# Attention counted and released bank by bank: two heads to a semaphore step instead of four

### What is the reference?

```python
for i in range(DEPTH):                                   # DEPTH = 4, HEADS = 8, hd = 16, NTOK = 197
    y = layernorm(h, ln1_w[i], ln1_b[i])
    qkv = (y @ qkv_w[i] + qkv_b[i]).reshape(B, NTOK, 3, HEADS, hd)
    q, k, v = qkv.transpose(2, 0, 3, 1, 4)
    attn = softmax(einsum('bhnd,bhmd->bhnm', q, k) * hd ** -0.5, axis=-1)
    o = einsum('bhnm,bhmd->bhnd', attn, v).transpose(0, 2, 1, 3).reshape(B, NTOK, DIM)
    h = h + (o @ proj_w[i] + proj_b[i])
    y = layernorm(h, ln2_w[i], ln2_b[i])
    y = gelu(y @ fc1_w[i] + fc1_b[i])
    h = h + (y @ fc2_w[i] + fc2_b[i])
```

### What does the change do?

The four counts of the scores, the maxima, the keys and the exponentials go from 8 to 16 in a pass: each is now raised after a bank (two heads), not after two banks (four heads). TensorE waits for the bank that it is about to overwrite and signals after two heads. VectorE takes the maxima in two reductions of 394 columns, ScalarE the exponentials in two activations of 394 columns. Waits of other ticks on these counts are renumbered. The order of the ticks, the buffers and the arithmetic stay.

```diff
-        PER = {"a_scores": 8, "a_max": 8, "a_keys": 8, "a_exp": 8}
+        PER = {"a_scores": 16, "a_max": 16, "a_keys": 16, "a_exp": 16}
...
-                                done(sp, "a_keys", shift(u, -2), 7)
+                                done(sp, "a_keys", shift(u, -2), 15)
...
                     if name == "scores":
                         if i < 2 and t == 0:
                             pe.wait_ge(s_stacked[par][g], VC(u, NLD))
-                        done(pe, "a_max", u, 2 * i + t - 1)
                         for hh in range(HG):
+                            if hh % 2 == 0:
+                                done(pe, "a_max", u, 2 * (2 * i + t - 1) + hh // 2)
                             last = pe.matmul(ps[0:KT[t], hh // 2, (hh % 2) * NT:(hh % 2 + 1) * NT],
                                              qs[:, HG * g + hh, b * NT + t * P:b * NT + t * P + KT[t]],
                                              ks[:, HG * g + hh, b * NT:(b + 1) * NT], start=True, stop=True)
-                        last.then_inc(sems["a_scores"], 1)
+                            if hh % 2 == 1:
+                                last.then_inc(sems["a_scores"], 1)
...
                     elif name == "keys":
                         if t == 0:
                             done(pe, "a_mrows", u, i)
-                        done(pe, "a_exp", u, 2 * i + t - 1)
                         for hh in range(HG):
+                            if hh % 2 == 0:
+                                done(pe, "a_exp", u, 2 * (2 * i + t - 1) + hh // 2)
                             o = ps[0:KT[t], 2 + hh // 2, (hh % 2) * NT:(hh % 2 + 1) * NT]
                             pe.matmul(o, ks[:, HG * g + hh, b * NT + t * P:b * NT + t * P + KT[t]],
                                       qs[:, HG * g + hh, b * NT:(b + 1) * NT], start=True, stop=False)
                             last = pe.matmul(o, msel[:, hh, 0:KT[t]], mrows[:, ap, 0:NT], start=False, stop=True)
-                        last.then_inc(sems["a_keys"], 1)
+                            if hh % 2 == 1:
+                                last.then_inc(sems["a_keys"], 1)
                     elif name == "values":
-                        done(pe, "a_exp", u, 2 * i + 1)
+                        done(pe, "a_exp", u, 2 * (2 * i + 1) + 1)
...
                     if name == "keys":
-                        done(sc, "a_keys", u, 2 * i + t)
                         done(sc, "a_pv", u, i - 2)
-                        sc.activation(probs[0:KT[t], ap, t].rearrange("p (a b) n -> p a (b n)", a=2),
-                                      ps[0:KT[t], 2:4, 0:2 * NT], ACT.Exp).then_inc(sems["a_exp"], 1)
+                        for j in range(2):
+                            done(sc, "a_keys", u, 2 * (2 * i + t) + j)
+                            sc.activation(probs[0:KT[t], ap, t, 2 * j:2 * j + 2].rearrange("p b n -> p (b n)"),
+                                          ps[0:KT[t], 2 + j, 0:2 * NT], ACT.Exp).then_inc(sems["a_exp"], 1)
...
                     if name == "scores":
-                        done(dve, "a_scores", u, 2 * i + t)
-                        dve.tensor_reduce(negmax[0:KT[t], ap, t], ps[0:KT[t], 0:2, 0:2 * NT].rearrange(
-                            "p a (b n) -> p a b n", b=2), AX.X, ALU.max, negate=True).then_inc(sems["a_max"], 1)
+                        for j in range(2):
+                            done(dve, "a_scores", u, 2 * (2 * i + t) + j)
+                            dve.tensor_reduce(negmax[0:KT[t], ap, t, 2 * j:2 * j + 2], ps[0:KT[t], j, 0:2 * NT].rearrange(
+                                "p (b n) -> p b n", b=2), AX.X, ALU.max, negate=True).then_inc(sems["a_max"], 1)
                     elif name == "max":
-                        done(dve, "a_max", u, 2 * i + 1)
+                        done(dve, "a_max", u, 2 * (2 * i + 1) + 1)
...
-                        done(dve, "a_keys", u, 2 * (i - 2) + 1)
+                        done(dve, "a_keys", u, 2 * (2 * (i - 2) + 1) + 1)
```

### Where does the old version spend its time?

How to read it: one execution, slowest core, us unless ns; L and a number is a source line. 1 busy time by engine, 2 the same in 40 slices (tenths; PEclk the granted TensorE clock), 3 DMA queues, 4 the chain that set the end, 5 groups by cost and what they waited for, 6 DMA issues and landing times. The chain is left out here.

```text
span 6401.7 us, 101417 instructions
## 1 busy us (share of the span) xinstructions
PE 5107.0 (80%) x30082; PEld 2856.0 (45%) x30082; DVE 4691.5 (73%) x8874; ACT 3617.5 (57%) x5729; POOL 1968.3 (31%) x1119
## 2 busy tenths in 40 slices
PE   8978888888888888888888885777677677777776
PEld 2235555555555555555555551333333333333332
DVE  2037666666676676666766664999999999999997
ACT  4546666556666566665666653555555555555554
POOL 0000000000000011000001004666666666666665
PEclk9989999999999999999999996888888888888888
DMA  9953333233333233332333321333223223233332
GB/s 107 110 63 48 45 45 45 46 46 47 46 48 46 43 46 48 47 46 41 46 45 45 46 37 57 104 104 101 102 100 101 98 101 107 98 100 109 104 101 84
DMA packets 354957, 448.73 MB, mean 70 GB/s; under 512 B 45079, under 2 KB 288704, under 8 KB 354848
## 3 DMA queue, kind: packets, MB, share of 16 engines
q1 hardware_dynamic: 354848, 447.41, 36.4%
HBM read 282.94 MB, written 9.38 MB: 46 GB/s over the span
## 5 line engine op out<-in xcount | busy, mean ns | idle before, releaser
L726 ACT ACTIVATE arena<-ps 128x788 f32<-128x788 f32 (+1 forms) x1024 | 843.0, 823 | 1109.0 <-PE ps L643 1107.6
L1143 POOL TENSOR_TENSOR arena<-arena 128x916 f32<-128x916 f32 x512 | 1125.0, 2200 | 732.8 <-DVE arena L1477 564.4
L1381 ACT ACTIVATE ps<-arena 128x456 f32<-128x456 f32 x1024 | 650.1, 641 | 1050.6 <-DVE arena L1477 1049.2
L830 DVE TENSOR_REDUCE arena<-ps 128x4 f32<-128x788 f32 (+1 forms) x1024 | 994.3, 971 | 186.7 <-PE ps L624 177.0
L1477 DVE TENSOR_TENSOR_SCAN arena<-ps,arena 128x458 f32<-128x458 f32 x1024 | 1078.1, 1093 | 50.0 <-DVE arena L1485 40.0
L521 POOL TENSOR_SCALAR arena<-arena 128x788 bf16<-128x788 f32 x128 | 108.5, 847 | 3055.9 <-DVE arena L806 3055.9
L641 PE MATMUL ps<-arena 96*128 96x197 bf16 (+1 forms) x4096 | 827.6, 256 | 22.8 <-issue 7.0
L643 PE MATMUL ps<-arena 128*128 128x197 bf16 (+1 forms) x4096 | 826.2, 255 | 0.0
L624 PE MATMUL ps<-arena 96*128 96x197 bf16 (+1 forms) x4096 | 543.6, 256 | 195.6 <-DVE arena L830 186.5
L1255 PE MATMUL ps<-arena 128*128 128x458 bf16 x1024 | 298.2, 374 | 407.3 <-DVE arena L1485 407.3
L1485 DVE TENSOR_TENSOR arena<-arena,ps 128x916 f32<-128x916 f32 x512 | 556.6, 1087 | 57.2 <-PE ps L1255 56.2
(11 more groups left out here) (195 smaller groups left out, 8590.8 us busy)
## 6 DMA issues: line engine op xcount, KB each, us to landing
arena<-brows SPq DMA_DIRECT2D x512, 458.0 KB, 3.8
arena<-arena SPq DMA_DIRECT2D x1536, 98.5 KB, 4.2
arena<-in_x SPq DMA_DIRECT2D x192, 196.0 KB, 19.2
out<-arena SPq DMA_DIRECT2D x32, 128.0 KB
out<-arena SPq DMA_DIRECT2D x32, 101.0 KB
brows<-arena SPq DMA_DIRECT2D x32, 57.2 KB, 1.8
arena<-in_txt SPq DMA_DIRECT2D x32, 32.0 KB, 3.4
arena<-in_L_tok_qkv_w SPq DMA_DIRECT2D x4, 192.0 KB
```

The source lines that it names most:

```text
L726: sc.activation(probs[0:KT[t], ap, t].rearrange("p (a b) n -> p a (b n)", a=2), ps[0:KT[t], 2:4, 0:2 * NT], ACT.Exp).then_inc(sems["a_exp" ...
L830: dve.tensor_reduce(negmax[0:KT[t], ap, t], ps[0:KT[t], 0:2, 0:2 * NT].rearrange("p a (b n) -> p a b n", b=2), AX.X, ALU.max, negate=True) ...
L1143: pool.tensor_tensor(flat(inp[:, n % 2]), flat(du[:, par]), flat(brep[:, n % RING]), ALU.mult).then_inc(sems["m_inp"], 1)
L1381: sc.activation(images(ps[:, k, 0:S2])[:, :, 1:S], images(delta[:, par, k])[:, :, 1:S], ACT.Exp, scale=amat[:, n:n + 1]).then_inc(sems["m_ ...
```

### What were the times without the change?

| | |
|---|---|
| time, median of 3 runs | 6398.84 us (6391.39 to 6407.9) |
| the profiled execution's own time | 6403.48 us |
| its span | 6401.7 us |
| mean granted TensorE clock | 0.915 |
| TensorE, products | 5107.0 us busy (80%) |
| TensorE, weight loads | 2856.0 us (45%), overlapping the products |
| VectorE | 4691.5 us (73%) |
| ScalarE | 3617.5 us (57%) |
| GpSimd | 1968.3 us (31%) |

### Did it help?

New time over old: 0.9763, so faster.

The changed kernel takes 6245.1 us (median of 4 runs, 6236.24 to 6249.37) against 6395.11 us of the kernel before in the same comparison: a ratio of 0.9763, 95% interval 0.974 to 0.9787. It is 150 us faster; 25 us slower had been forecast.

A forecast was written before the change was run, and what follows sets the result against it. TensorE was taken as the busiest engine, held by the maxima and the chain to the square. Per pass 0 - 0.2 + 0.3 + 0.1 = 0.2 us, in 128 passes about 25 us slower: 6422 us, range 6365 to 6480.

The forecast's parts named there:

- The step that failed first: TensorE's wait for a maximum: two score products run about 0.17 us early, second half ends 0.16 us later, 0 won.
- The second step: ScalarE's exponentials: 0.2 us won once in a pass on the way to the square, 0.3 to 0.4 us lost elsewhere.
- no key product waits for an exponential: TensorE's listed waits hold none of this kind, so the exponentials' release was said not to hold the keys up.
- the loss that the forecast had named: Normalizations on back-to-back ScalarE: two or three exponentials of a pass add 0.14 us each, 0.3 to 0.4 us lost.
- The third step: TensorE's 16 more waits in a pass: 0.045 us estimated for one, 0.1 us exposed in a pass.
- the price of two halves: Splitting each operation in two: 161 ns more for a reduction on VectorE, 143 ns more for an exponential on ScalarE.
- the square on ScalarE comes 0.2 us or more earlier: Exponential waiting for keys starts about 0.35 us earlier, costs 0.14 more: 0.2 us won towards the square per pass.
- two early score products hardly shorten the pass by themselves: At the maxima wait, the first two score products save about 0.17 us, offset by a maximum ending 0.16 us later.

### Why was the prediction wrong?

The main cause: the change is 150 us faster for two reasons of equal weight, and the forecast of 25 us slower had one of them with the wrong sign and the other not at all. A pass over two images in which TensorE's clock stays at 2.4 GHz fell from 25.17 to 24.58 us (75 us over 127 passes), most of it by the earlier exponentials: with them alone it fell to 24.71. And the passes in which the clock falls to 1.2 GHz went from 68 to 26 of 127, because TensorE's one long wait for the maxima in each pass, up to 1.6 us, became waits of at most 1.1 us (73 us).

**The step that failed first: the wait for a maximum was put at "nothing is won", since two score products run 0.17 us earlier and the second half of the maximum ends 0.16 us later.** For the length of an undisturbed pass that is nearly so: splitting the maxima alone gave 0.06 us of pass, and starting two score products early is worth 0.09 us. But the forecast took the wait as idle time and no more. In one pass of the trace before, TensorE stops for 1.60 us, resumes, and 1.2 us later has half its clock for 3.45 us; value products that take 0.88 us take 1.53, and the projection 2.58 instead of 1.59. Such a pass took 26.96 us; with the same wait and no fall it took 25.39. The sign was in the profile before the change: the granted clock in its slices of the layers reads 9 tenths, and the timeline shows the same products in two lengths.

```profile
PEclk9989999999999999999999996888888888888888
```

Two runs isolate it. Filling that wait in the old kernel with 13 products that nothing reads left the undisturbed pass at 25.17 us, cut the passes with a fall from 68 to 8 of 127 and took 116 us off the time. Taking from the new kernel only the early release of the banks made the wait 1.6 us again, raised the passes with a fall from 26 to 63, and cost 66 us. In all the pairs compared (old kernel against new, against either half alone and against the filled wait; new kernel against the one without early release), each us less at 1.2 GHz goes with 0.44 to 0.48 us less of what the 127 passes take beyond their undisturbed length.

The Trainium skill, page "TensorE: Matmul & The Clock Gate", section "A second HAM failure mode: psum-queue depth-cycling", tells of a kernel whose small idle times between groups of products, when it cycles through PSUM banks, make the clock swing between half and full. This trace agrees that it swings: the granted clock is 0.51 in the stretch behind the 1.60 us wait and 1.00 around it.

**The second step: the balance on ScalarE, 0.2 us won and 0.3 to 0.4 lost in a pass.** With the exponentials alone split, an undisturbed pass fell by 0.46 us, to 24.71. The cost of two halves had been sized well (143 ns forecast, 165 measured). What was wrong is where it was charged: it was charged to two or three exponentials of every pass, and the earlier start was credited to one. The start half a tile earlier can help at each exponential that ScalarE waits for. The rows show a place that the forecast had counted as a loss, the exponential ahead of a normalization (line 691 before, 695 after); first the kernel before, whose pass begins at 1826.75, then the kernel after, whose pass begins at 1667.54:

```profile
1839.50 0.93 PE L598 MATMUL ps<-arena,mean 128*128 128x394 f32 x2 [0.71 <-ACT arena L703]
...
1841.51 0.83 ACT L726 ACTIVATE arena<-ps 128x788 f32<-128x788 f32 x1 [2.06 <-PE ps L643]
...
1842.23 0.56 ACT L691 ACTIVATE ps<-ps,eps_col 128x394 f32<-128x394 f32 x1
1842.38 0.11 PEld L641 LDWEIGHTS ps<-arena 96*69 96x69 bf16 x1 [0.49 <-ACT arena L726]
1842.39 0.28 PE L641 MATMUL ps<-arena 96*69 96x197 bf16 x1
```

```profile
1679.87 0.93 PE L598 MATMUL ps<-arena,mean 128*128 128x394 f32 x2 [0.42 <-ACT arena L707]
...
1681.53 0.89 ACT L731 ACTIVATE arena<-ps 128x394 f32<-128x394 f32 x2 [1.71 <-PE ps L646]
...
1682.30 0.57 ACT L695 ACTIVATE ps<-ps,eps_col 128x394 f32<-128x394 f32 x1
...
1682.57 0.11 PEld L644 LDWEIGHTS ps<-arena 96*69 96x69 bf16 x1 [0.31 <-ACT arena L731]
1682.58 0.28 PE L644 MATMUL ps<-arena 96*69 96x197 bf16 x1
```

From the statistics product (line 598) to the exponential are 2.01 us before (1839.50 to 1841.51) and 1.66 after: it starts 0.35 us earlier, and even with its dearer halves the normalization behind it follows 2.43 instead of 2.73 us after that product. So 0.30 us is gained where 0.14 had been charged.

**The forecast also said that no key product waits for an exponential.** That came from the waits listed for products. The weight load in front of a product can hold the wait, and the list for weight loads has it once in each pass (1000 to 3000 us, before and after):

```profile
PEld ps L641 <- ACT arena L726: 37.0, 75, 0.5
```

```profile
PEld ps L644 <- ACT arena L731: 24.4, 78, 0.3
```

In the two timelines above the load of the keys' weights sits idle for the exponential 0.49 us before and 0.31 after, and the keys start 15.64 us into the pass before (1842.39 - 1826.75) and 15.04 after. Along these two undisturbed passes, both with the shorter wait, the lead of the new kernel over the old grows and then shrinks:

```
at                                           lead
value products behind the long wait           0.13 us
statistics product (waits for the square)     0.42 us
keys behind an exponential                    0.60 us
first feed-forward product (line 606)         0.70 us
next unit's statistics product (line 574)     0.65 us
next query product (waits for the residual)   0.58 us
```

The last two lines are where the loss that the forecast had named would lie, later normalizations on a busy ScalarE; no run isolates that cause. The loss is 0.12 us in a pass and not 0.3 to 0.4.

**The third step: 0.1 us for the 16 further waits of TensorE in a pass.** None shows. Key products of the new kernel follow each other every 0.09 us across the new wait, and eight of them take 0.86 us from start to end in both kernels, as four score products take 0.51.

What was right: the price of two halves (161 ns forecast and 141 measured on VectorE, 143 and 165 on ScalarE), that the square on ScalarE comes 0.2 us or more earlier (its wait fell from 0.71 to 0.42 us), and that two early score products hardly shorten the pass by themselves. What stays open: why the clock falls behind only some of the waits of one length (49 of 59 at 1.6 us in the old kernel, 19 of 60 at 1.1 us in the new), and so why the two halves of the change, run alone (56 us for the maxima and 76 us for the exponentials by the medians), give 132 us together and not 150. Filling the wait that is left in the new kernel was not tried.

### What carries over to other kernels?

Read the granted clock by stretch before sizing a wait of TensorE: a wait that recurs in every pass can cost as much behind its end as in itself, here 1.6 us in each pass whose clock fell behind a wait of 1.6. Breaking such a wait in two, or filling it with products that nobody needs, can be worth doing where it shortens no chain. And when an operation is split so that it can start early, credit the early start at every place where the engine waits for its input, not at the one that is listed, and look at the waits of the weight loads too.

### What was unexpected on the hardware?

The clock fell behind waits of only 1.1 to 1.6 us in a TensorE that was busy for 1734 of the 2000 us from 1000 to 3000 us in the kernel before. It often fell only after the engine had resumed: in the pass shown 1.2 us after (the wait ended at 2013.19 us, the granted clock is 1.00 until 2014.35 and 0.51 from there), elsewhere from 0.2 us before the end of the wait to 2.0 us behind it. In the new kernel it fell in none of the 63 passes whose wait was 0.9 to 1.0 us. 1664 useless products, 1.29 us in each pass, made the old kernel 1.85% faster.
